# Router and low-rank products moved into the norm between two layers, rows of the first layer held in SBUF

## The diff under test

The last pass: the transposed rows are copied straight to `a_all`, 128 KB per partition of SBUF, in place of a store and a load of `sc_a`; statistics of two steps together (512 columns) are taken two steps later, after the additions of the next odd step; the sums, the last blocks and x are loaded at other points and to other places; TensorE waits for each PSUM bank by itself. Between the layers: no scaling on ScalarE, VectorE scales and adds in one instruction (without the mean's term, which is added at the end of the second layer, column `m[:, 6:7]`); both barriers go; while the next tile is summed, the router and the low-rank factors of the tile before are computed as one product of 136 columns per tile, the experts are chosen per tile, the weighted low-rank factors are transposed and copied to `hw_sb`. The second layer's weights are loaded from the fourth and sixth transposed tile on. At the start of the groups one sum of input blocks and one wait for a store come later.

```diff
@@ last pass, TensorE
-        pe.wait_ge(vl, 12 * hp + 4)
-        if hp > 0:
-            pe.wait_ge(vl, 12 * (hp - 1) + 12)
-            pe.wait_ge(al_, 4 * hp)
-        buf = acc[(N_G + hp) % 2]
+        pe.wait_ge(vl, VL_AT["add", hp, 3])
+        if hp == 0:
+            pe.wait_ge(ve, ven(N_G - 1, "c00"))
+        buf = lacc[hp % 2]
         for r in range(4):
+            if hp > 0:
+                pe.wait_ge(al_, 4 * (hp - 1) + r + 1)
...
@@ last pass, VectorE
+        def rows_statistics(k, n0):
+            v.wait_ge(al_, 4 * (2 * k + 1) + 4)
+            for tt in range(8):
+                o = (tt * 8 + k) * 6
+                c = tt * D + k * 512
+                v.bn_stats(bns[:, o:o + 6], a_all[:, c:c + 512]).then_inc(vl, 1)
...
-            for tt in range(8):
-                r, j = tt // 2, tt % 2
-                v.wait_ge(al_, 4 * hp + r + 1)
-                o = (tt * HP + hp) * 6
-                v.bn_stats(bns[:, o:o + 6], rtm[hp % 2][:, tt * 256:(tt + 1) * 256]).then_inc(vl, 1)
+            if hp % 2 and hp >= 3:
+                rows_statistics((hp - 3) // 2, hp)
+        rows_statistics(HP // 2 - 1, HP)
...
@@ last pass, ScalarE and loads
-                s_.activation(rtm[hp % 2][:, r * NT:(r + 1) * NT], PB[4 + r][:, :],
+                s_.activation(rows[:, 2 * r:2 * r + 2, hp * 256:(hp + 1) * 256],
+                              PB[4 + r][:, :].rearrange("p (t d) -> p t d", t=2),
                               AF.Copy).then_inc(al_, 1)
...
+        for hp in range(2, HP):
+            sp.wait_ge(plt, 4 * (hp - 2) + 4)
+            sums_in(sp, hp)
+            if hp == 8:
+                activations_in(sp, 0)
+        sp.wait_ge(pl, 4 * HP)
+        sp.wait_ge(plt, 4 * (HP - 2) + 4)
+        activations_in(sp, 1)
...
@@ between the layers, VectorE
+            v.scalar_tensor_tensor(rows, rows, lncol[:, tt:tt + 1], xm[tt][:, :], ALU.mult,
+                                   ALU.add).then_inc(v6, 1)
...
+        row_sum(0)
+        for tt in range(8):
+            if tt < 7:
+                row_sum(tt + 1)
+            v.wait_ge(p6, 4 * tt + 4)
+            v.tensor_copy(xl_block(tt, 24, 8), PB[3][:, :].bitcast(BF16).rearrange(
+                "p (c t) -> p c t", c=8)).then_inc(v6, 1)
+            if tt >= 2:
+                dve_weigh(v, tt - 2)
+            if tt >= 1:
+                dve_choose(v, tt - 1)
...
@@ between the layers, TensorE
+        t0 = (tt % 4) * 128
+        group(pe, PB[4 + tt % 2][:, 0:136],
+              [(xl(hc, tt // 4)[:, t0:t0 + 128], wra8[:, hc * 136:(hc + 1) * 136])
+               for hc in range(HC)]).then_inc(p7, 1)
...
+            if tt >= 1:
+                pe_route(pe, tt - 1)
+            if tt >= 2:
+                pe_turn_lora(pe, tt - 2)
+        pe_route(pe, 7)
...
@@ between the layers, ScalarE
+            if tt < 7:
+                normed(tt + 1)
+            for r in range(3):
                 s_.wait_ge(p6, 4 * tt + r + 1)
...
+            if tt >= 2:
+                act_lora(s_, tt - 2)
+            if tt >= 1:
+                act_weight(s_, tt - 1)
...
@@ between the layers, loads and stores
+            sp.wait_ge(v6, v6s(tt, 1))
+            sp.dma_start(sc_x2[tt], a_all[:, tt * D:(tt + 1) * D]).then_inc(x2_out[tt % 2], 16)
+            if tt + 2 < 8:
+                sp.wait_ge(x2_out[tt % 2], 16 * (tt // 2 + 1))
+                sp.wait_ge(a6, a6s(tt, 2))
+                activations_in(sp, tt + 2)
...
@@ weights, GpSimd's queue
+            if hp == 5:
+
+                gp.dma_start(wra8[:, :], w_ra_p).then_inc(lora_in, 16)
...
             if c == 0:
-                gp.wait_ge(x6_in[0], 64)
-                gp.wait_ge(x6_in[1], 64)
+                gp.wait_ge(p6, 16)
             elif c == 1:
-                gp.wait_ge(p7, 4)
+                gp.wait_ge(p6, 24)
```

More of the change, by code:

```diff
@@ L95, in build_core_program @@
     identb = at("identb_sb", 512, [128, 128], BF16)
-    esel_sb = at("esel_sb", 1792, [8, 128])
+    hwt = [at("hwt%d" % b, 768 + 256 * b, [128, 128], BF16) for b in range(2)]
+    rt = [at("rt%d" % b, 1280 + 160 * b, [128, 40]) for b in range(2)]
     lncol = at("lncol", 2336, [128, 32])
@@ L140, in build_core_program @@
     mv1 = [at("mv1%d" % i, R0 + (66 + i) * KB, [128, 8]) for i in range(2)]
[L142 to L156, removed]
+    lxs = [at("lxs0", X0 + 56 * KB, [128, 4 * T_CORE], BF16),
+           at("lxs1", X0 + 8 * KB, [128, 4 * T_CORE], BF16)]
+    wl = [at("wl%d" % b, X0 + (32 + 4 * b) * KB, [128, 2 * SC * 128], BF16) for b in range(2)]
+    lacc = [at("lacc0", X0 + 40 * KB, [128, 4 * NT]), at("lacc1", X0, [128, 4 * NT])]
+    a_all = at("a_all", R0, [128, 8 * D])
+    bns = at("bns", W0 + 59.5 * KB, [128, 8 * 8 * 6])
+    mv = at("mv", W0 + 58.25 * KB, [128, 16])
+    xm_at = [X0 + 16 * KB, X0 + 32 * KB] + [R0 + 16 * i * KB for i in range(6)]
+    xm = [at("xm%d" % i, o, [128, D]) for i, o in enumerate(xm_at)]
+    xlnb = [at("xlnb%d" % i, o, [128, D], BF16) for i, o in enumerate(xm_at)]
+    bns6 = [at("bns6%d" % b, W0 + (58.5 + 0.25 * b) * KB, [128, 48]) for b in range(2)]
+    mv6 = at("mv6", W0 + 58.375 * KB, [128, 16])
+    wra8 = at("wra8", W0 + 48 * KB, [128, HC * 136], BF16)
     wbk = [at("wbk%d" % b, R0 + 32 * b * KB, [128, HC * NT], BF16) for b in range(2)]
@@ L341, in acc_stores, with v6s, v6e, a6s @@
         return 16 * ((g - G_D) // 2 + 1)
[L343 to L348, removed]
+    VL_AT = {}
+    for hp_ in range(HP):
+        for c_ in range(4):
+            VL_AT["add", hp_, c_] = len(VL_AT) + 1
+        if hp_ % 2 and hp_ >= 3:
+            for t_ in range(8):
+                VL_AT["bn", (hp_ - 3) // 2, t_] = len(VL_AT) + 1
+    for t_ in range(8):
+        VL_AT["bn", HP // 2 - 1, t_] = len(VL_AT) + 1
+    VL_END = len(VL_AT)
+    def v6s(tt, k):
+        return 13 * tt + max(tt - 1, 0) + k
+    def v6e(tt):
+        return 13 * min(tt + 2, 8) + tt + 1
+    def a6s(tt, k):
+        return 2 * tt + 3 * max(tt - 1, 0) + k
+    def a6e(tt, k):
+        return 2 * min(tt + 2, 8) + 3 * tt + k
     def group(pe, out, pairs):
@@ L511, in pe_last_pass @@
                 if hp > 0:
[L512 to L516, removed]
+                    pe.wait_ge(vl, VL_AT["add", hp - 1, c])
+                for s in range(SC):
+                    if hp == 0 and c == 0 and s % 4 == 0:
+                        pe.wait_ge(lx_in[s // 4], 16)
+                    o = (s % 4) * T_CORE + n * NT
+                    inst = pe.matmul(PB[c][:, :], wl[hp % 2][:, (8 * i + s) * 128:(8 * i + s + 1) * 128],
+                                     lxs[s // 4][:, o:o + NT], start=(s == 0), stop=(s == SC - 1),
+                                     skip_group_check=True)
+                inst.then_inc(pl, 1)
             if hp > 0:
@@ L519, in pe_last_pass, with v7n, pe_route, pe_turn_lora @@
         pe_turn(pe, HP - 1)
-        pe.wait_ge(plt, 4 * HP)
-        bar_wait(pe, 1)
+    def v7n(tt, k):
+        return 11 * tt + k
+    def pe_route(pe, tt):
+        if tt == 0:
+            pe.wait_ge(lora_in, 16)
+        pe.wait_ge(a6, a6e(tt, 3))
+        pe.wait_ge(v6, v6e(tt))
+        if tt >= 2:
+            pe.wait_ge(v7, v7n(tt - 2, 11))
+        else:
+            pe.wait_ge(al_, 4 * HP)
+        t0 = (tt % 4) * 128
+        group(pe, PB[4 + tt % 2][:, 0:136],
+              [(xl(hc, tt // 4)[:, t0:t0 + 128], wra8[:, hc * 136:(hc + 1) * 136])
+               for hc in range(HC)]).then_inc(p7, 1)
+    def pe_turn_lora(pe, tt):
+        pe.wait_ge(v7, v7n(tt, 11))
+        if tt >= 2:
+            pe.wait_ge(a7h, tt - 1)
+        pe.transpose(PB[6 + tt % 2][:, :].bitcast(BF16)[:, 0:128], hwt[tt % 2][:, :],
+                     identb[:, :]).then_inc(p7h, 1)
     def pe_mid(pe):
         for tt in range(8):
-            pe.wait_ge(a6, a6n(tt, 3))
+            pe.wait_ge(a6, a6s(tt, 2))
             for r in range(4):
                 if tt > 0:
-                    mid_bank_free(pe, tt - 1, r)
+                    if r < 3:
+                        pe.wait_ge(a6, a6e(tt - 1, r + 1))
+                    else:
+                        pe.wait_ge(v6, v6e(tt - 1))
                 inst = None
@@ L533, in pe_mid @@
                     inst = pe.transpose(pbb[:, j * 128:(j + 1) * 128],
-                                        xlnb[tt % 2][:, c * 128:(c + 1) * 128], identb[:, :])
+                                        xlnb[tt][:, c * 128:(c + 1) * 128], identb[:, :])
                 inst.then_inc(p6, 1)
[L536 to L555, removed]
-        for tt in range(8):
[L557 to L568, removed]
+            if tt >= 1:
[3 more added lines that the diff above has]
+        pe_route(pe, 7)
     BLOCKS = [(c, tt) for c in range(HB_ROWS) for tt in range(8)]
@@ L580, in v9s @@
     def v9s(tt, k):
-        return 5 * tt + k
+        return 6 * tt + k
     def pe_base(pe):
-        pe.wait_ge(v7, 21)
         for j, (c, tt) in enumerate(BLOCKS):
             b = c % 2
+            if j == 2:
+                pe_turn_lora(pe, 6)
```

(190 more changed lines are left out.)

178 lines of the change are left out of this document (41 added, 137 removed).

## The program it belongs to

```python
def layer0(h):                       # h: layernorm of x, 4096 columns
    up, gate = h @ up_w.T, h @ gate_w.T
    delta = gate - local_point
    out = up @ local_approx_output.T
    for m in 1..6:                   # powers of delta, times up; m > 4 only where |delta| <= 2.5
        out += term(m, delta, up) @ fuse_weight[:, :, m - 1].T
    return out + (silu(h @ ffn_gate_w.T) * (h @ ffn_up_w.T)) @ ffn_down_w.T

def layer1(h):                       # 8 experts, the best 2 of a token, rank 16
    base = h @ W_base.T + b_base
    rw, sel = top_k(h @ W_router.T, 2)
    w = one_hot_sum(softmax(rw), sel)
    lora = einsum('ter,te,eor->to', einsum('td,erd->ter', h, A), w, B) * 2.0
    return base + lora

x = x + layernorm(layer0(layernorm(x)))
x = x + layernorm(layer1(layernorm(x)))
```

## Where the time went without the edit

| what | value |
|---|---|
| profiled execution, time / span of the slowest core | 4880.39 / 4878.9 us |
| spans of the eight cores | 4857.4 to 4878.9 us |
| TensorE busy, share of the span | 89% |
| VectorE, ScalarE busy | 47%, 10% |
| mean granted TensorE clock, eight cores | 0.947 to 0.950 |
| DMA of the core | 792.45 MB, mean 162 GB/s |
| chain that ended last, TensorE / DMA / VectorE | 81% / 10% / 4% |

### Its profile

One profiled execution on the slowest core, in us unless ns is written; L12 is line 12 of the kernel. 1 busy time (PEld: TensorE's weight loads), 2 busy tenths in 40 slices (PEclk: granted clock), 3 DMA queues, 4 the chain that ended last, 5 costly groups with the idle time before them and its releaser, 6 DMA issues.

```text
span 4878.9 us, 53785 instructions; the slowest of 8 cores (4857.4 to 4878.9 us)
## 1 busy us (share of the span) xinstructions
PE 4358.5 (89%) x19958; PEld 2005.8 (41%) x20356; DVE 2315.0 (47%) x3226; ACT 484.3 (10%) x635; POOL 209.3 (4%) x394
## 2 busy tenths in 40 slices
PE   5979999999999999998998998989989974179986
PEld 3434444444444444443443443434434432134432
DVE  5565554545454545454444554645646534521114
ACT  4320000000000000000000000000000012410001
POOL 0000000000000000000000000000000000000000
PEclk8989999999999999999999999999989987589998
DMA  6875555555555555557768988888888777955669
GB/s 173 179 174 116 109 102 109 103 108 109 103 110 105 109 104 110 105 108 186 171 147 220 217 215 209 207 218 215 213 217 206 198 194 215 292 123 112 147 145 295
DMA packets 184542, 792.45 MB, mean 162 GB/s; under 512 B 21080, under 2 KB 95072, under 8 KB 125792
## 3 DMA queue, kind: packets, MB, share of 16 engines
q0 software_dynamic: 64096, 356.61, 44.8%
q1 hardware_dynamic: 115296, 376.28, 22.2%
q10 hardware_dynamic: 4896, 56.10, 3.5%
HBM read 938.81 MB, written 206.70 MB: 235 GB/s over the span
## 4 chain that ended last, share of the span: by engine, by line
PE 81%; DMA 10%; DVE 4%; issue 2%; ACT 2%; SPq 1%; DVEq 0%; ACTq 0%; POOL 0%; POOLq 0%
PE P L462 67%; PE P L594 9%; DMA slot<-hx 5%; PE P L354 4%; DMA lx<-t_sb 1%; DMA wbk<-w_b_p 1%; DMA xraw<-x_in 1%; DVE xm L864 1%; DVE bns L867 1%; SPq L1195 1%; ACT xlnb L1143 1%; ACT a_tm L1132 1%; DMA hx<-CB 0%; DMA xm<-x_in 0%; DMA lxs<-lx 0%
## 5 line engine op out<-in xcount | busy, mean ns | idle before, releaser
L462 PE MATMUL P<-slot,ws 128*128 128x512 bf16 x4938 | 1126.1, 386 | 109.2 <-DMA slot<-hx 102.8
L722 DVE TENSOR_TENSOR ws<-raw,raw 128x2048 bf16<-128x2048 bf16 (+2 forms) x628 | 696.8, 1110 | 817.7 <-PE P L462 814.1
L462 PE MATMUL P<-XS,ws 128*128 128x512 bf16 x3652 | 824.8, 379 | 4.0
L462 PEld LDWEIGHTS P<-slot,ws 128*128 128x128 bf16 x5040 | 498.5, 99 | 723.9 <-issue 148.8
L462 PE MATMUL P<-XQ,ws 128*128 128x512 bf16 x2447 | 550.4, 380 | 30.8 <-DVE ws L722 28.0
L462 PEld LDWEIGHTS P<-XS,ws 128*128 128x128 bf16 x3728 | 364.8, 98 | 439.8
L462 PE MATMUL P<-XS,raw 128*128 128x512 bf16 x2415 | 541.3, 379 | 2.6
L594 PE MATMUL P<-wbk,XQ 128*128 128x512 bf16 x2006 | 457.2, 383 | 26.7 <-DMA wbk<-w_b_p 23.0
L462 PE MATMUL P<-slot,raw 128*128 128x512 bf16 x1977 | 446.1, 379 | 2.1
L462 PEld LDWEIGHTS P<-XQ,ws 128*128 128x128 bf16 x2496 | 244.7, 98 | 324.5 <-issue 31.5
L462 PEld LDWEIGHTS P<-XS,raw 128*128 128x128 bf16 x2464 | 241.1, 98 | 290.7
(11 more groups left out here) (154 smaller groups left out, 2214.0 us busy)
## 6 DMA issues: line engine op xcount, KB each, us to landing
raw<-w_ff_p POOLq DMA_DIRECT2D x155, 1024.0 KB, 14.2
sc_p<-acc SPq DMA_DIRECT2D x80, 1024.0 KB, 4.7
acc<-sc_p SPq DMA_DIRECT2D x80, 1024.0 KB, 13.1
raw<-w_dn_p POOLq DMA_DIRECT2D x96, 832.0 KB, 13.6
raw<-w_dn_p POOLq DMA_DIRECT2D x64, 768.0 KB, 15.5
hx<-HB SPq DMA_DIRECT2D x39, 896.0 KB, 4.6
slot<-hx ACTq DMA_DIRECT2D x20, 1664.0 KB, 26.0
wbk<-w_b_p POOLq DMA_DIRECT2D x32, 1024.0 KB, 24.5
```

The source lines that it names most:

```text
L462: inst = pe.matmul(bank[BANK_OF[i]][:, :], wt[:, o + k * 128:o + (k + 1) * 128], x[:, k * NT:(k + 1) * NT], start=(k == 0 and not ADDS[i]) ...
L722: v.tensor_tensor(to[:, 0:n], x, y, op).then_inc(vw, 1)
```

## On the chip

The edit saved 3.2% of the run time.

The changed kernel takes 0.9677 of the time before (95% interval 0.9618 to 0.9736). The median of its first four runs is 4836.02 us only because in two of them (4946 and 5297 us) one die ran at a lower clock, as in some runs of before. The other four of the six on record took 4719.40, 4725.63, 4727.36 and 4751.04 us, against 4888.67 and 4888.69 before: they differ among themselves by up to 32 us, so that differences of this size between two kernels are read from the stages and not from the whole time. The profiled execution took 4725.63 us, its slowest core 4724.1.

The account below looks back on a forecast made before the run. The prediction took TensorE to be held up by other engines where the change acts. Savings of 55 + 17 + 32 + 35, about 139 us, from undisturbed runs near 4890 us gave 4750 us, range 4700 to 4820.

Parts of the forecast that it names:

- Last pass: First layer's last pass: statistics two steps later and no row store cut steps from 13.54 to 9.4 us, saving 55 us.
- The first tile's x: Between the layers: the first tile waited 17.92 us for x; loading it ahead saves 17 us.
- Norm loop: Between the layers: VectorE alone sets the beat, 17.2 us per tile in place of 22.05, saving 32 us.
- Router: From the last transposes to the second layer's product: 47 us fall to about 12, saving 35 us.
- The second layer and the output: Second layer's product: starts earlier by what is saved ahead of it, its own length untouched.
- The way to slower: Router's 11 us per tile join the 22.05 us loop in series, last pass stays load-bound: about 4915 us; slower 0.02.

## Looking back

### Why the prediction was right

The main cause: stages in which engines waited for each other in turn were made to overlap. The largest term is the last pass of the first layer, 56.0 us: VectorE's statistics no longer stand in front of the additions that TensorE waits for, and with them put back alone 51 us of that were gone. Of the 154.8 us between the two profiled spans 143.6 lie in the four stages named first below; the rest is 2.8 us ahead of them and 8.4 us in the second layer's product and output. Predicted were 139 us and 4750 us; measured were 4719 to 4751 us in the four comparable executions against 4889, inside the range of 4700 to 4820.

- **Last pass, predicted 55 us, measured 56.0.** The reason given was that VectorE's statistics stand in front of the additions that TensorE waits for; the prediction moved them, dropped the store and took the reload of sums as the next limit. This is shown: with the statistics alone put back in the changed kernel, the last pass went from 159.5 to 210.8 us, the kernel to 4774.5 us at the lowest. But moving the statistics does not do it alone. Moved in the kernel before, they brought 17 us only (212.2 to 195.3 us): the reload of sums, issued behind the store of rows in the same queue, then took 11.7 us to land and VectorE waited 98 us for it. With the reload put ahead of that store and the store kept, the pass took 165.2 us. So the two parts are worth 17 us (order alone) and about 1 us (no store, old order: 212.2 to 210.8) singly, and 53 together; the other 3.3 us of the 56.0 are a wait for the last input blocks, which are now loaded earlier. What the lost store gives is above all a free place for the reload in its queue: it goes out 1.5 us sooner and lands sooner. The store's bytes matter little, as most of the gain is had with them still moving. The Trainium skill says of such a queue ("DMA: Bandwidth & Descriptors", section on queues, rings and completion order) that on each DMA engine descriptors are consumed in ring order, though a later one may finish first. The swap of the two transfers agrees (reload 11.7 to 10.4 us, store 8.5 to 13.5).

  That the forecast is met to 1 us is in part luck: a reload takes 7.8 us and not the 9.1 reckoned with, so that most steps run at TensorE's own 8.65 us, while two late reloads cost some 17 us (waits of 8.35 and 3.94 us and slower products behind them) where 9 were allowed. The load of low-rank weights, for which some of that was allowed, goes through GpSimd's queue and not through that of the reloads. And the products behind a wait were taken to start at a lower rate; the block at 4068.78 us before was granted 1.00 at first and 0.50 only later.
- **The first tile's x, predicted 17 us, measured 13.8** (25.8 to 12.0 us from the last transposes to the first sum). The wait for x is gone; in its place more of the statistics come last, 9.6 us of them behind the last additions, where 3.3 us came before.
- **Norm loop, predicted 32 us, measured 31.8; that the number fits so well is luck.** VectorE alone was to set a beat of 17.2 us. It sets 15.96 us where x is there, but five of the eight sums wait for x, 20.9 us in all, most while the second layer's weights are loaded; 6 us were allowed for that. The x of a tile is loaded to where the sums of the tile two before stood, so its load waits until these are stored: the store issued at 4112.47 us took 25.5 us, the load behind it went out at 4138.10, and its sum waited 11.94 us; the two stores in the chain of waits ahead of the weights took 13.1 and 14.8. What the overlap of tiles is worth is shown: without it, all else kept, the loop takes 182.5 us, 41 more. The smaller traffic was no cause that any run shows: before, no sum from the second tile on waited for a transfer. What shortened a tile besides the overlap is most likely the scaling that ScalarE no longer does (before, VectorE waited 2.6 us per tile for it); without router work and without overlap a tile took 19.32 us in place of 22.05. Over the loop that is some 19 us (an estimate from this one tile), which the router's work, some 4.7 us per tile where nothing overlaps, more than takes up again.
- **Router, predicted 35 us, measured 42.0** (47.1 to 5.1 us between the last transposes and the product). The term was set too small: 12 us were to remain, 5 do. With the router put behind the loop, in its new narrow form, 28.9 us lie there and the kernel takes 4751.5 us at the lowest: of the 42 us some 18 come from the new form (with the second barrier gone) and 24 from hiding it. Hiding is nearly free because the loop waits for x in any case: without the router in it the loop is only 2.5 us shorter.
- **The second layer and the output, predicted unchanged, measured 8.4 us shorter.** This was not tested, and its cause stays open. TensorE's wait for weights there fell from 23.0 to 19.5 us (it fell on every core, by 1 to 5 us), and the time from the last product to the end from about 47 to 42 us.
- The way to slower, in which the router's 11 us per tile join a loop still in series while the last pass gains nothing, did not come about in either half. With the overlap of tiles alone taken out, the router added some 4.7 us per tile (24.0 in place of 19.3) and not 11, and the kernel, with the last pass's gain in it, took 4762.6 us.

Left open: in the changed last pass two of the reloads took long, and TensorE waited 8.4 and 3.9 us behind them. The chain of waits of the changed kernel (start, us, what):

```profile
3914.72 15.87 DMA lacc<-sc_p
...
3969.60 12.52 DMA lacc<-sc_p
```

The first ran beside the load of low-rank weights, issued at 3913.90 and landing in 16.5 us; the second was issued 8.3 us behind a load of x (2 MB) in the same queue. That these two loads are the cause is read from their times only.

### What to carry to other kernels

An instruction that waits for a later stage holds up what stands behind it on its engine: here VectorE stood 124 us in statistics that waited for rows while TensorE's next additions were queued behind them. Put what another engine waits for first, and statistics that nobody needs yet last. The same held for a DMA queue here: with a store that nobody waits for issued behind the load that VectorE waits for, and not ahead of it, a pass went from 195.3 to 165.2 us. A DMA share of 1.00 is no proof of a limit; ask who waits for a transfer. When one such wait is taken away, look for the next one right behind it before summing up: here neither of two edits was worth a third of what both were worth.

### What the runs showed of the hardware

After most of the longer waits TensorE ran part of its next products at the lower of its two clock levels, 1.2 in place of 2.4 GHz (granted 0.50 and 1.00). In the changed last pass 32 products took 7.07 us after waits of 0.35 and 0.89 us, but 9.67 us after one of 8.35 and 9.51 us after one of 3.94:

```profile
3931.59 9.67 PE L515 MATMUL P<-lxs,wl 128*128 128x512 bf16 x32 [8.35 <-DVE lacc L848]
...
3952.01 7.07 PE L515 MATMUL P<-lxs,wl 128*128 128x512 bf16 x32 [0.35 <-DVE lacc L848]
...
3983.11 9.51 PE L515 MATMUL P<-lxs,wl 128*128 128x512 bf16 x32 [3.94 <-DVE lacc L848]
```

The first of these in two windows (columns as in the windows of the stages; the third number from the right is the granted clock):

```profile
3931.59:3936.00 4.41, 4.41 (x11) 1.57 (x12) 1.89 (x4) 0.00 (x0) 0.00 (x0) 0.50 0.62 193
3937.00:3941.26 4.26, 4.26 (x22) 2.06 (x21) 1.38 (x2) 0.00 (x0) 0.00 (x0) 1.00 0.00 0
```

In the kernel before nearly every step had a wait of about 3.04 us and then took about 8.75 us; the granted clock of the pass rose from 0.88 to 0.95 with the waits gone. So a wait of 3 us cost nearly 5 (3.04, and 8.75 in place of 7.07). There the products did not start at the lower level but fell to it: the block at 4068.78 us was granted 1.00 up to 4070, 0.50 from 4071 to 4073 and 1.00 again from 4074. Nor does the length of the wait alone decide: the last block before, after the same 3.04 us, took 7.07 us, and in the kernel before with later statistics a wait of 2.31 us was followed by 8.75 us, while with the reload put ahead of the store one of 2.38 us was followed by 7.07. In that last run waits of 0.8 to 2.4 us stood before thirteen of the sixteen blocks, and the pass kept a granted clock of 0.99.

Exp and Sqrt in turn on ScalarE cost a table load each time. VectorE waited 0.41 us for Sqrt where no Exp had come between, and 1.68 us where one had:

```profile
4087.76 0.16 DVE L889 SCALAR_TENSOR_TENSOR mv<-mv 128x1 f32<-128x1 f32 x1 [0.41 <-ACT mv L1158]
...
4103.99 0.16 DVE L889 SCALAR_TENSOR_TENSOR mv<-mv 128x1 f32<-128x1 f32 x1 [1.68 <-ACT mv L1158]
```

The Trainium skill ("ScalarE: Activation LUTs", What ACT_TABLE_LOAD costs) gives about 1283 ns for the load and about 1380 ns for a drain, 2.66 us in all. Here the load shows with 1.28 us and the wait grows by 1.27, so no drain is seen. That holds also where ScalarE was busy right up to the load: its copies ended at 4094.55 us, the load began at 4094.56, and Exp began at 4095.86.
